# Causal attention: all projections ahead of one pipeline over pairs of heads, with two row tiles and two column tiles of TensorE

## The reference, cut to the stage that changes

The kernel computes a small model tower (embedding, attention, mixture of experts with LSTMs, state space, mixer). Only the first attention differs between the two kernels: 4 sequences of 512 tokens, 8 heads of width 64, float32.

## Time and profile before

| what | value |
|---|---|
| time of the kernel, median of 3 | 5461.35 us |
| profiled execution: its own time, span of its core | 5468.28 us, 5466.2 us |
| PE, DVE, ACT busy, share of the whole span | 94%, 76%, 44% |
| mean granted TensorE clock | 0.974 of full speed |
| attention stage: first load issued, next stage's first work | 64.90 us, 402.46 us |
| from one sequence's start to the next (DVE copy of `axb`, 70.6 to 320.2 us, four of them) | 83.2 us |
| stretch of the eight heads of the first sequence | 87.5 to 149.5 us |
| output projection of one sequence | 3.84 us |

### The profile page before, as it was taken

How to read it: one execution, slowest core, us unless ns; L and a number is a source line. 1 busy time by engine, 2 the same in 40 slices (tenths; PEclk the granted TensorE clock), 3 DMA queues, 4 the chain that set the end, 5 groups by cost and what they waited for, 6 DMA issues and landing times. The chain is left out here.

```text
span 5466.2 us, 259189 instructions
## 1 busy us (share of the span) xinstructions
PE 5139.2 (94%) x108704; PEld 3584.3 (66%) x108704; DVE 4154.1 (76%) x19277; ACT 2402.4 (44%) x8358; POOL 1154.8 (21%) x5133
## 2 busy tenths in 40 slices
PE   7888879999999996999999999999999999989895
PEld 4545433333333332899999999999999999974442
DVE  4555566666666664999999999999999999982225
ACT  2333346555555553444444444444444444433332
POOL 0000001111111110333333333333333333330000
PEclk9998989999999998999999999999999999999997
DMA  0002354454454443011101111011111111102110
GB/s 13 0 0 96 121 137 84 92 110 103 88 118 86 107 101 150 20 39 24 39 16 39 39 24 39 24 31 39 24 39 30 25 39 24 39 17 77 63 38 12
DMA packets 378265, 301.72 MB, mean 55 GB/s; under 512 B 145993, under 2 KB 357065, under 8 KB 372458
## 3 DMA queue, kind: packets, MB, share of 16 engines
q1 hardware_dynamic: 377886, 298.01, 22.8%
HBM read 178.94 MB, written 119.01 MB: 55 GB/s over the span
## 5 line engine op out<-in xcount | busy, mean ns | idle before, releaser
L1387 PE MATMUL bank<-lparts,lstate 128*32 128x256 bf16 x98304 | 2697.0, 273 | 56.9 <-PEq L1330 46.6
L1387 PEld LDWEIGHTS bank<-lparts,lstate 128*32 128x32 bf16 x98304 | 2463.7, 97 | 290.7 <-issue 47.5
L1398 DVE STREAM_TRANSPOSE ltz<-bank 128x256 f32<-128x256 f32 x2048 | 920.8, 450 | 8.9 <-PE bank L1387 3.9
L1462 ACT ACTIVATE ltc<-lgc 128x16 f32<-128x16 f32 x2049 | 443.3, 216 | 1029.7 <-DVE lgc L1419 1029.7
L1476 POOL TENSOR_TENSOR wh<-lgate,ltc 128x16 f32<-128x16 f32 x2052 | 474.3, 231 | 1796.6 <-ACT ltc L1462 1724.8
L1203 ACT ACTIVATE wh<-bank 128x512 f32<-128x512 f32 x1024 | 550.1, 600 | 484.2 <-PE bank L990 483.7
L1115 DVE TENSOR_REDUCE bnegmax<-bank 128x1 f32<-128x512 f32 x1024 | 654.3, 682 | 131.9 <-PE bank L972 131.6
L1457 ACT ACTIVATE lgate<-lz 128x48 f32<-128x48 f32 x2048 | 498.6, 243 | 523.5 <-DVE lz L1409 523.5
L1483 POOL COPY ltz<-wh 128x64 f32<-128x64 f32 x2048 | 605.5, 296 | 0.0
L1405 DVE TENSOR_TENSOR lhalf<-ltz 128x128 f32<-128x128 f32 x2048 | 582.7, 285 | 11.4 <-POOL ltz L1483 7.3
L1052 PE MATMUL bank<-xT,bw 128*128 128x512 f32 x1024 | 489.4, 602 | 2.7 <-DVE bzs L1136 1.9
(11 more groups left out here) (210 smaller groups left out, 4545.7 us busy)
## 6 DMA issues: line engine op xcount, KB each, us to landing
zx<-bzs SPq DMA_DIRECT2D x32, 2048.0 KB, 7.3
wh<-zx SPq DMA_DIRECT2D x64, 1024.0 KB, 7.5
qk<-eparts SPq DMA_DIRECT2D x96, 256.0 KB, 2.6
bqp<-qk SPq DMA_DIRECT2D x192, 128.0 KB, 4.8
bkp<-qk SPq DMA_DIRECT2D x192, 128.0 KB, 8.0
hs<-wh SPq DMA_DIRECT2D x32, 512.0 KB, 5.7
cmemT<-hs SPq DMA_DIRECT2D x32, 512.0 KB, 4.3
vx<-evx SPq DMA_DIRECT2D x16, 544.0 KB, 3.7
```

Of the source, the lines that this page charges most:

```text
L1387: last = nc.tensor.matmul(bank[x][32 * q:32 * q + 32, 0:256], top[:, x, e, k].rearrange("p m r -> p (m r)"), parts[:, way, g, k, n, e, q], ...
L1398: nc.vector.transpose(tz[:, x].rearrange("p (n w) -> p n w", w=SLOT)[:, :, 0:32], bank[x][:, 0:256].rearrange("p (n c) -> p n c", n=BLOCKS ...
L1462: nc.scalar.activation(tc[:, x], gc[:, x, 1], ACT.Tanh).then_inc(tanhed[x], 1)
```

```diff
 def causal_attention(core, d):
...
+    nc, bank = core.nc, core.bank
+    PAIRS_IN = AH // 2
+    ALL = B * PAIRS_IN
+    QUARTER = 2 * PAIRS_IN + BT
+    A0, B0, A13, B13, AB2 = range(5)
+    SCORE_BANKS = ((0, 1), (2, 3))
+    TURN_BANKS = (4, 5, 7, 4, 5)
     with ExitStack() as ctx:
         w = core.sb(ctx, "aw", [P, 4, AH * ADK])
...
+        fold = core.sb(ctx, "afold", [P, 2, 2, P])
+        fold16 = core.sb(ctx, "afold16", [P, 2, 2, P], BF16)
+        qT = core.sb(ctx, "aqT", [P, PAIRS_IN, TOK])
+        kT = core.sb(ctx, "akT", [P, PAIRS_IN, TOK])
+        v = core.sb(ctx, "av", [P, TILES, AH * ADK])
+        p = core.sb(ctx, "ap", [P, 2, 2, BT, S])
+        pT = core.sb(ctx, "apT", [P, 2, 5, S])
+        negmax = core.sb(ctx, "anegmax", [P, 2, BT, 2])
+        total = core.sb(ctx, "atotal", [P, 2, BT, 2])
+        inv = core.sb(ctx, "ainv", [P, 2, BT, 2])
+        (loaded, folded, projected, kept_v, kept_a, scored, maxed, exped, inverted, normed, turned, turn_kept_v,
+         turn_kept_a, valued, out_kept, o_mm, o_kept) = core.sems(
+            "at", "loaded folded projected keptv kepta scored maxed exped inverted normed turned tkeptv tkepta "
+                  "valued outkept omm okept")
+        def width(qt):
+            return (qt + 1) * P
+        def projection(i):
+            b, n = divmod(i, QUARTER)
+            return b, n
+        def kept_before(i):
+            return i // 2, (i + 1) // 2
+        def projected_to(i):
+            b, n = projection(i)
+            if n < 2 * PAIRS_IN:
+                side, n = divmod(n, PAIRS_IN)
+                return (qT, kT)[side][:, n, b * S:(b + 1) * S]
+            return v[:, b * BT + n - 2 * PAIRS_IN]
+        def turned_at(head, kt):
+            return (((A0, B0)[head], 0), ((A13, B13)[head], 0), (AB2, head * 2 * P), ((A13, B13)[head], 3 * P))[kt]
         with nc.Block() as block:
             @block.sync
             def _(sp):
                 sp.dma_start(w[:], d["attn_w"]).then_inc(loaded, 16)
...
+                for half in range(2):
+                    for part in range(2):
+                        rows = slice(half * ADK, (half + 1) * ADK)
+                        sp.dma_start(fold[rows, part, 0], d["ident"][part * ADK:(part + 1) * ADK]).then_inc(loaded, 16)
+                        sp.dma_start(fold[rows, part, 1], d["causal"][part * ADK:(part + 1) * ADK]).then_inc(loaded, 16)
+                sp.wait_ge(loaded, 9 * 16)
+            @block.tensor
+            def _(pe):
+                def project(i):
+                    b, n = projection(i)
+                    if i >= 8:
+                        pe.wait_ge(*((kept_a, kept_before(i - 7)[1]) if i % 2 == 0 else (kept_v, kept_before(i - 7)[0])))
+                    if n < 2 * PAIRS_IN:
+                        side, n = divmod(n, PAIRS_IN)
+                        nc.tensor.matmul(bank[i % 8][:], w[:, side, n * P:(n + 1) * P], core.xT[:, b * S:(b + 1) * S],
+                                         start=True, stop=True).then_inc(projected, 1)
+                    else:
+                        t = b * BT + n - 2 * PAIRS_IN
+                        nc.tensor.matmul(bank[i % 8][:], core.xT[:, t * P:(t + 1) * P], w[:, 2], start=True,
+                                         stop=True).then_inc(projected, 1)
+                def score(u):
+                    pair, qt = divmod(u, BT)
+                    b, n = divmod(pair, PAIRS_IN)
+                    if u >= 2:
+                        pe.wait_ge(exped, 2 * (u - 1))
+                    lo, hi = qt * P, (qt + 1) * P
+                    for head in range(2):
+                        rows = slice(head * ADK, (head + 1) * ADK)
+                        nc.tensor.matmul(bank[SCORE_BANKS[u % 2][head]][:, 0:hi], qT[rows, n, b * S + lo:b * S + hi],
+                                         kT[rows, n, b * S:b * S + hi], start=True, stop=False)
+                    for part in range(2):
+                        for head in range(2):
+                            rows = slice(head * ADK, (head + 1) * ADK)
+                            last = nc.tensor.matmul(bank[SCORE_BANKS[u % 2][head]][:, lo:hi], fold16[rows, part, 0],
+                                                    fold16[rows, part, 1], start=False, stop=part == 1)
+                    last.then_inc(scored, 1)
+                def turn(pair, piece):
+                    if piece == A0:
+                        pe.wait_ge(normed, BT * (pair + 1))
+                        if pair > 0:
+                            pe.wait_ge(turn_kept_a, 3 * pair)
+                    elif piece == B0:
+                        if pair > 0:
+                            pe.wait_ge(turn_kept_v, 2 * pair)
+                    elif piece == B13:
+                        pe.wait_ge(turn_kept_v, 2 * pair + 1)
+                    elif piece == AB2:
+                        pe.wait_ge(turn_kept_a, 3 * pair + 1)
+                    for head in range(2):
+                        for kt in range(BT):
+                            to, at = turned_at(head, kt)
+                            if to != piece:
+                                continue
+                            for qt in range(kt, BT):
+                                lo = at + (qt - kt) * P
+                                last = nc.tensor.transpose(bank[TURN_BANKS[piece]][:, lo:lo + P],
+                                                           p[:, pair % 2, head, qt, kt * P:(kt + 1) * P], core.ident[:])
+                    last.then_inc(turned, 1)
+                def values(pair):
+                    b, n = divmod(pair, PAIRS_IN)
+                    if pair > 0:
+                        pe.wait_ge(out_kept, pair)
+                    for kt in (0, 1, 3, 2):
+                        if kt == 0:
+                            pe.wait_ge(turn_kept_v, 2 * pair + 1)
+                            pe.wait_ge(turn_kept_a, 3 * pair + 1)
+                        elif kt == 1:
+                            pe.wait_ge(turn_kept_a, 3 * pair + 3)
+                        elif kt == 2:
+                            pe.wait_ge(turn_kept_v, 2 * pair + 2)
+                        for head in range(2):
+                            piece, at = turned_at(head, kt)
+                            last = nc.tensor.matmul(bank[6][head * ADK:(head + 1) * ADK, kt * P:S],
+                                                    v[:, b * BT + kt, (2 * n + head) * ADK:(2 * n + head + 1) * ADK],
+                                                    pT[:, pair % 2, piece, at:at + S - kt * P], start=kt == 0,
+                                                    stop=kt == 2)
+                    last.then_inc(valued, 1)
+                pe.wait_ge(loaded, 9 * 16)
+                for i in range(B * QUARTER):
+                    project(i)
+                pe.wait_ge(folded, 1)
+                pe.wait_ge(kept_v, B * QUARTER // 2)
+                pe.wait_ge(kept_a, B * QUARTER // 2)
+                for step in range(ALL + 1):
+                    if step < ALL:
+                        score(BT * step)
+                        score(BT * step + 1)
+                    if step > 0:
+                        turn(step - 1, A0)
+                        turn(step - 1, B0)
+                        turn(step - 1, A13)
+                    if step < ALL:
+                        score(BT * step + 2)
+                        score(BT * step + 3)
+                    if step > 0:
+                        turn(step - 1, B13)
+                        turn(step - 1, AB2)
+                        values(step - 1)
+                for t in range(TILES):
+                    if t % BT == 0:
+                        pe.wait_ge(out_kept, min(PAIRS_IN * (t // BT + 1), ALL))
+                    for n in range(PAIRS_IN):
+                        last = nc.tensor.matmul(bank[t // BT][:, t % BT * D:(t % BT + 1) * D],
+                                                qT[:, n, t * P:(t + 1) * P], w[:, 3, n * D:(n + 1) * D],
+                                                start=n == 0, stop=n == PAIRS_IN - 1)
+                    if t % BT == BT - 1:
+                        last.then_inc(o_mm, 1)
             @block.vector
             def _(dve):
...
+                def keep_projection(i):
+                    dve.wait_ge(projected, i + 1)
+                    if projection(i)[1] < PAIRS_IN:
+                        nc.vector.tensor_scalar(projected_to(i), bank[i % 8][:], float(ADK) ** -0.5, None, ALU.mult
+                                                ).then_inc(kept_v, 1)
+                    else:
+                        nc.vector.tensor_copy(projected_to(i), bank[i % 8][:]).then_inc(kept_v, 1)
+                def largest(u):
+                    pair, qt = divmod(u, BT)
+                    dve.wait_ge(scored, u + 1)
+                    for head in range(2):
+                        nc.vector.tensor_reduce(negmax[:, pair % 2, qt, head:head + 1],
```

(149 more changed lines are left out.)

## The result

The changed kernel takes 5326.37 us (median of 4 runs, 5325.80 to 5327.12) against 5461.06 us of the kernel before on the same chip: a ratio of 0.9752, 95% interval 0.9735 to 0.9769, or 134.7 us less. The forecast was 5360 us within 5332 to 5398: the direction was right, the gain was a third larger than said, and the time lies 6 us under the range.

The account below looks back on a forecast made before the run. The prediction took the stage as bound by TensorE and the waits around it: 88 us less in the heads plus 17 outside minus 4 for loads, 101 us off 5461, so 5360 us, within 5332 to 5398.

Parts of the forecast that it names:

- That tiles side by side overlap: In TensorE's matmuls: column tiles run together elsewhere in this kernel, 27 ns each for 273 ns matmuls; row tiles assumed alike.
- TensorE's time per pair: In the heads: values 2.8 us, scores 2.7, transposes 3.4, masks about 0.8, together 9.7 us a pair.
- VectorE close behind, with stalls from two pairs of score banks: In the heads: VectorE keeps about 8.9 us a pair; with only two pairs of score banks, a step takes 10 us.
- Masks: In the heads: masks cost TensorE 2.85 us for two heads before, and about 0.8 us as bfloat16.
- Outside the heads: Rest of the attention stage: projections 43 us, output projections 15, filling and draining 8, latencies 2; 68 against 85, 17 less.
- the longer chain: Loads ahead of the attention stage: costs about 4 us more, the first wait included.

Follow-up runs that it names:

- run 12: Not a label of a run: words of "now they run 12 and 8 at a time", said of the changed kernel's transposes.

## Why the prediction was wrong

**The main cause, stated outright.** The kernel is faster because a pair of heads now costs TensorE 7.90 us and not 15.5, and TensorE sets the pace. 16 x 7.6 = 121.6 us of the stage's 137.6 come from there. From the start of one group of matmuls to the start of the next, values fell from 5.2 to 2.30 us a pair, scores from 4.52 to 2.47, transposes from 4.0 to 2.49 and masks from 1.78 to 0.64. Putting the scores of both heads on one row tile cost 2.60 us a step (7.90 to 10.50), issuing the values head by head 1.56 (to 9.46), the float32 mask 2.11 (to 10.01), and all three together 5.8 (to 13.70, ratio 0.991 against 0.9752). Not all of the 2.11 us is gain: from start to start the masks fell by 1.14 us a pair, and the other 1 us goes to changes of tile height that the kernel before did not have between scores and masks. What the three leave is the new order: transposes and values took 9.2 us a pair before and 6.22 with all three undone, 3.0 less. Two waits of 0.46 us for evictions are part of it; that the rest comes from value matmuls which no longer alternate with short runs of transposes is argued and not shown.

**That tiles side by side overlap: right, and for row tiles only assumed.** The kernel before showed it for column tiles alone (98304 matmuls of 273 ns in 2697 us). With both heads on one row tile the widest pair of score tiles took 1.78 us in place of 0.91, which shows it for float32 and 64 rows.

**TensorE's time per pair: the step that failed.** The forecast added 2.8 us of values, 2.7 of scores, 3.4 of transposes and 0.8 of masks to 9.7 us, and took 10. Measured: 2.30, 2.47, 2.49 and 0.64, in all 7.90. The first three terms came from the busy time of each group of instructions, halved where tiles overlap; the 0.8 us of masks had no row behind it. But a group's busy time holds the tail of its last matmul, in which the next group already runs (a row of scores before is 0.49 us long, and its mask starts 0.32 us after it): in the eight heads the four groups add up to 22.4 + 21.4 + 13.7 + 11.4 = 68.9 us, 17.2 a pair, while the engine was busy only 57.3 and a pair took 15.5. The transposes, not halved by anything, carried half of the error (3.4 said, 2.49 measured), the values 0.5 us, the scores 0.2. Before, the transposes ran in three short runs a head, each with such a tail, and now they run 12 and 8 at a time. Scaled by 57.3/68.9 the 9.7 us would have been 8.1. The step of 10 against 7.90 is 2.1 x 16 = 34 us, nearly all that the forecast was off.

**VectorE close behind, with stalls from two pairs of score banks: the first half right, the second wrong.** The forecast took 8.9 us of VectorE a pair and 0.3 us of waits on top of TensorE. VectorE is busy 7.64 us. The copy of each pair's values, 0.69 us, had moved to ScalarE, which the forecast missed. The copies of the turned weights fell by 0.87 us, from four (mean 557 ns) to two (681 ns), and the forecast let its reciprocals make up for that; there are two more of them a pair and not three, worth 0.3 us. Without the scaling of one head VectorE was busy 6.68 us and the step stayed at 7.90; without masks the step fell only to 7.77. The weight loads of the scores do wait up to 0.4 us a step for the exponentials that free their banks, but TensorE is busy with earlier matmuls meanwhile: with VectorE relieved that wait was gone and the step still 7.90. So two pairs were enough.

**Masks: the right sign, the gain said too large.** Counted as 2.85 us a pair falling to 0.8; from start to start they fell from 1.78 to 0.64. In the new kernel the float32 mask of 128 rows costs 2.11 us a step more than the light one: 2.38 us for itself in place of 0.64, 0.5 more in the scores of 64 rows ahead of it, and 0.1 less in the transposes behind it.

**Outside the heads: nearly right.** Forecast 17 us less, and 4 lost to loads, so 13. The stage without its pairs fell from 337.56 - 248 = 89.6 us to 199.93 - 126.4 = 73.5, so 16 less: projections 45.3 us (43 said), filling and draining 4.4 (8 said), output projections and the end 16.4 (17 said). The first projection starts 7.44 us after the first of nine loads is issued; before, the first matmul came 6.2 us after it, so the longer chain costs 1.2 us and not 4.

## What to carry to other kernels

Two tiles of TensorE can nearly halve a matmul's cost, float32 too (0.91 us for 1.78 with row tiles, 2.30 for 3.86 with column tiles), if the matmuls of the two tiles alternate in the queue, which was tried for column tiles alone. Count the changes of tile height, and move a small full-height matmul (here a mask) into the same tiles. To size a new schedule, take start-to-start times from the timeline, or scale the groups until they add up to the engine's busy time. Then compare it with the next engine: here the gain would have ended at 7.75 us by VectorE, so any further work on TensorE alone is worth 0.13 us a step.

## What the runs showed of the hardware

The overlap hangs on the order of issue. The same 16 value records in two column tiles took 2.30 us with the heads in turn and 3.86 us head by head. The Trainium skill, page "TensorE: Matmul & The Clock Gate", section "Part 3: Packing small matmuls — row/col tiling", says that matmuls start and end in program order. The two times agree: head by head, the second head's matmuls did not pass the first head's, which stood ahead of them in the queue.

A change of tile height cost 0.10 to 0.15 us, by the scores ahead of a full-height mask (0.42 in place of 0.32 us, 1.06 in place of 0.91). Four bfloat16 masks of 64 rows took 0.11 us ahead of a score of 64 rows and 0.21 ahead of a full-height transpose.

At the start of a sequence TensorE ran at half pace in some cases and not in others, even after the same idle time. In the kernel before it stood idle 7.7, 3.2, 3.2 and 3.1 us ahead of the four sequences. The clock granted in the windows behind was 0.56 and 0.54 for the first two, so mostly the lower of its two levels (1.2 GHz), and 1.00 for the other two. The same eight query records took 6.66, 5.29, 3.70 and 3.70 us, so the slow stretches cost 4.6 us in all:

```profile
70.60:78.00 7.40, 6.88 (x9) 2.88 (x10) 0.43 (x1) 3.07 (x5) 0.00 (x0) 0.56 0.00 0
155.70:159.30 3.60, 3.52 (x5) 1.61 (x6) 0.03 (x1) 1.13 (x2) 0.00 (x0) 0.54 0.00 0
...
238.00:245.00 7.00, 5.94 (x14) 2.77 (x15) 1.74 (x3) 3.67 (x5) 0.00 (x0) 1.00 0.00 0
```

The changed kernel pays it once, after 8.9 us of idle time:

```profile
72.50 10.16 PE L329 MATMUL bank<-xT,aw 128*128 128x512 f32 x16 [8.91 <-DMA afold<-in_causal]
```

Its first records stand 0.86 us apart until 78.6 us and 0.43 after, which cost about 3 us (an estimate: seven records at 0.43 us more), while the window's clock column says 1.00. The column missed it there: the spacing of equal records is the safer witness.
